# A pre-norm retention layer with experts: sums of states added in PSUM, and the orders of five engines redrawn

## The chip, the cores and the metric

The kernel runs on the eight cores of one Trainium2 chip. Each core computes two of sixteen sequences on its own; nothing is exchanged. The metric is the device time of the slowest core in microseconds. A core has five engines that run their own instruction lists and wait for each other through semaphores: PE (matmuls), DVE (vector), ACT (scalar), POOL (GpSimd, no access to PSUM) and SP (the queue that issues the transfers).

## What is computed

The reference, cut to what matters; `x` is (16, 512, 128) in float32, 16 heads of 8, 8 experts of which 2 count:

```python
def attn(x):                                   # x is layernorm(x)
    q, k, v = (x @ w.T for w in (wq, wk, wv))  # 16 heads of 8
    D = where(i >= j, gamma[h] ** (i - j), 0)
    y = (q @ k.T * D) @ v                      # no softmax
    mean, var = y.mean((tokens, d)), y.var((tokens, d))   # one of each per head and sequence
    y = (y - mean) * rsqrt(var + 1e-5) * gn_w + gn_b
    return y @ wo.T
def ffn(x):                                    # x is layernorm(x)
    top2 of softmax(x @ router_w) -> weights cw
    routed = sum_e cw[e] * silu(x @ w1[e]) @ w2[e]
    gate, up = split(x @ shared_gate_up)
    return routed + sigmoid(x @ shared_gate_w) * ((silu(gate) * up) @ shared_down)
x = x + attn(layernorm(x)); x = x + ffn(layernorm(x))
```

## The kernel before

A core has sequences s = 0, 1 of 512 tokens, in four tiles of 128 and two halves h (or p) of 256. Names with arguments below are the helper functions of the kernel; each engine's list is a sequence of such calls, written out by hand, and that order is what the change redraws.

For each half: DVE takes the mean and variance, POOL the power -1/2 (`rstd1`), DVE normalizes (`norm1`, L785, writes `xn`), PE transposes (`transpose_x`), ACT and DVE split the result into two float32r parts (`x_high`, `x_low` L746), and PE projects to q and k (`project_qk_high`, `project_qk_low`) and to k and v in the other layout (`project_kv`). DVE multiplies q and k by powers of gamma (`q_decay` L793, `keys_decay` L799, `tokens_decay` L815), and q is masked per head into `qbd` (`mask_q`: L578 on ACT, L444 on POOL, L806 on DVE; the tables MASK_ON_ACT and MASK_ON_POOL say who). ACT writes V into `vbd`, whose zeros are laid beforehand (`clear_v`: sequence 0 by POOL, 1 by ACT).

Attention is done in chunks of 64 tokens. `scores(s, p)` (L1204) gives the products within a chunk. They are multiplied by the causal mask either by DVE straight out of PSUM (`weigh_scores`, L821), or by POOL (L464), and then ACT first copies them out of PSUM (`raw_scores`); POOL_SCORES says which. What earlier chunks leave comes through states: `state_sums(s, p)` (L1220) sums v times k over full and half tiles into one PSUM bank `u`, `states(s, p)` on DVE turns these sums into the seven states `state_m` of a sequence, and `carried(s, p)` (L1246) applies them to q. `values(s, t)` (L1273) applies the weighed scores to V. The even and odd heads are put together (`even_heads` on ACT, `own_heads` L856 on DVE), the statistics go through DVE, a small matmul (`head_means`) and DVE (`gn_means` to `gn_epsilon` L887), POOL takes the power (`rstd_gn`), ACT normalizes (`gn_affine`, `group_norm`), PE multiplies by wo (`output`, L1289), and DVE adds the input (`residual`, L892). After the second layernorm (`norm2`, L918, writes `x2n`) PE transposes again (L1296), and the experts' part begins with `up_high(s)` (L1314). `logits`, `up_low`, eight `up`, and 24 or 28 groups of `down` (L1337) follow; DVE's `route` works out the weights, `combine` (DVE) and `weigh` (ACT) apply them, and POOL sums (`total`). w1 is split into two parts: `w1_high` on ACT, `w1_low(0)` and `w1_low(1)` (L456) on POOL, each half of the columns; `up_high(0)` needs both.

The eight PSUM banks are given out by a table, PSUM_PLAN: each bank has its list of uses, and `claim` makes PE wait until the previous use of that bank is freed by its reader (`freed`). So PE's order, the readers' orders and this table together set the waits.

These are the lines of the states before; the first is a product of all four sums with their decay, and the others add in SBUF:

```python
if p == 0:
    nc.vector.tensor_tensor(m[:, 0:4], u, state_decay[:, 0:4], ALU.mult)
    nc.vector.tensor_tensor(m[:, 2], m[:, 2], m[:, 1], ALU.add)
    nc.vector.scalar_tensor_tensor(m[:, 3], m[:, 1], tile_decay, m[:, 3], ALU.mult, ALU.add)
```

## Time and profile before

| | before |
|---|---|
| device time, three runs | 78.84, 80.23 and 80.71 us (median 80.23) |
| the profiled execution | 79.03 us, span of its slowest core 77.2 us (76.4 to 77.2) |
| busy, share of the span | PE 66.1 us (86%), DVE 58.9 (76%), ACT 40.6 (53%), POOL 36.7 (47%) |
| the chain that ended last | PE 61%, DVE 18%, DMA 7%, issue 5% |
| granted PE clock, mean of a core | 0.955 to 0.978 |

The span runs from the first to the last instruction of a core; 1.8 us of the device time lie around it. PE's clock is given as a share of its upper level, 2.4 GHz. "Idle before" is the time for which an engine had nothing to run ahead of a group, with the engine and line that released it. A busy share is an average over stages that have different limits, so the stages are read one by one.

### The profile page before, as it was taken

The page shows a single profiled execution, that of the slowest core. Times are in us where ns is not written, and L with a number is a line of the kernel's source. Part 1 is how long each engine was busy: PE and PEld are TensorE (multiplying, and loading weights), DVE is VectorE, ACT ScalarE, POOL GpSimd, SP SyncE. Part 2 cuts the span into 40 slices and gives each one's busy share as a digit, 9 for nine tenths or more (in the row PEclk, how much of TensorE's full clock was granted, in tenths as well). Part 3 has the DMA queues.
Part 4 walks back from the last instruction along what each step waited for, and adds up shares of the span by engine and source line. Part 5 has one row for each costly group of instructions (what it writes and reads, how often), then busy time and mean ns, then how long its engine had stood idle before and what let it go on. Part 6 is the DMA issues. An engine that isn't in the chain of part 4 may idle for free.

```text
span 77.2 us, 2206 instructions; the slowest of 8 cores (76.4 to 77.2 us)
## 1 busy us (share of the span) xinstructions
PE 66.1 (86%) x819; PEld 54.5 (71%) x819; DVE 58.9 (76%) x240; ACT 40.6 (53%) x109; POOL 36.7 (47%) x52
## 2 busy tenths in 40 slices
...
DMA packets 2730, 3.26 MB, mean 42 GB/s; under 512 B 544, under 2 KB 2464, under 8 KB 2720
## 3 DMA queue, kind: packets, MB, share of 16 engines
...
q8 instruction: 6, 0.10, 0.5%
...
## 4 chain that ended last, share of the span: by engine, by line
PE 61%; DVE 18%; DMA 7%; issue 5%; POOL 2%; ACT 2%; SPq 1%; POOLq 1%; ACTq 0%; DVEq 0%
PE bank L1337 19%; DMA wqkv<-in_wqkv 7%; PE bank L1146 7%; PE bank L1147 6%; PE bank L1148 6%; PE bank L1246 5%; PE bank L1273 4%; DVE x2n L918 3%; PE bank L1204 3%; PE bank L1289 3%; PE bank L1303 2%; PE bank L1220 2%; DVE state_m L835 2%; DVE xn L785 2%; PE bank L1314 1%
## 5 line engine op out<-in xcount | busy, mean ns | idle before, releaser
L1337 PEld LDWEIGHTS bank<-w,hh 128*128 128x128 f32 x144 | 17.2, 192 | 0.5
L1337 PE MATMUL bank<-w,hh 128*128 128x128 f32 x144 | 17.4, 275 | 0.0
L989 DVE SCALAR_TENSOR_TENSOR res<-bank,cw,res 128x128 f32<-128x128 f32 x24 | 8.3, 344 | 2.7 <-PE bank L1337 2.7
L464 POOL TENSOR_TENSOR sm<-sm,mats 128x512 f32<-128x512 f32 x8 | 10.0, 1276 | 0.1
L481 POOL TENSOR_TENSOR accs<-accs 128x256 f32<-128x256 f32 x7 | 5.1, 728 | 10.3 <-ACT accs L651 7.6
L643 ACT ACTIVATE hh<-bank 128x512 f32<-128x512 f32 x16 | 8.9, 610 | 0.3
L651 ACT ACTIVATE accs<-bank,cw 128x128 f32<-128x128 f32 x21 | 6.2, 368 | 4.8 <-PE bank L1337 4.8
L1246 PE MATMUL bank<-qt,state_m 64*64 64x128 f32 x56 | 4.6, 307 | 3.4 <-issue 2.1
L474 POOL TENSOR_TENSOR rs<-ve,mhalf 128x2 f32<-128x2 f32 x4 | 2.8, 701 | 9.6 <-DVE ve L911 9.6
L1146 PE MATMUL bank<-x2T_hi,w_hi 128*128 128x512 f32 x16 | 6.9, 428 | 0.0
L1246 PEld LDWEIGHTS bank<-qt,state_m 64*64 64x64 f32 x56 | 3.6, 151 | 4.6 <-issue 2.5
L1345 PE MATMUL bank<-idle_in 128*128 128x384 bf16 x19 | 5.8, 484 | 1.1 <-DVE idle_in L996 1.1
L578 ACT ACTIVATE qbd<-qt,mats 128x256 f32<-128x256 f32 x11 | 5.1, 499 | 2.5 <-DVE qt L793 2.4
L1147 PE MATMUL bank<-x2T_lo,w_hi 128*128 128x512 f32 x16 | 6.3, 395 | 0.0
L1148 PE MATMUL bank<-x2T_hi,w_lo 128*128 128x512 f32 x16 | 6.3, 394 | 0.0
L451 POOL TENSOR_TENSOR rs<-ve,mhalf 128x2 f32<-128x2 f32 (+1 forms) x3 | 2.4, 814 | 7.8 <-DVE ve L780 7.8
L989 DVE SCALAR_TENSOR_TENSOR accs<-bank,cw,accs 128x128 f32<-128x128 f32 x17 | 5.8, 343 | 0.0
L534 ACT ACTIVATE sm<-bank 128x512 f32<-128x512 f32 x8 | 4.6, 594 | 1.9 <-PE bank L1204 1.9
L821 DVE TENSOR_TENSOR sm<-bank,mats 128x512 f32<-128x512 f32 x8 | 5.1, 679 | 0.0
L1345 PEld LDWEIGHTS bank<-idle_in 128*128 128x128 bf16 x19 | 2.5, 136 | 3.4 <-issue 2.2
L1273 PE MATMUL bank<-sm,vbd 64*32 64x128 f32 x256 | 4.8, 274 | 0.0
L469 POOL TENSOR_TENSOR grs<-gve,mhalf 128x1 f32<-128x1 f32 x2 | 1.1, 565 | 7.5 <-DVE gve L887 7.5
...
## 6 DMA issues: line engine op xcount, KB each, us to landing
...
```

Source lines behind the costliest of these rows:

```text
L464: nc.gpsimd.tensor_tensor(weighed(s, p, g), weighed(s, p, g), rep(causal, 2 * HQ), ALU.mult).then_inc(pool_s, 1)
L481: nc.gpsimd.tensor_tensor(acc[:, 0:2, :], acc[:, 0:2, :], acc[:, 2:4, :], ALU.add).then_inc(pool_moe, 1)
L643: nc.scalar.activation(out, bank("up", s, n)[:, :], ACT.Silu).then_inc(act_silu, 1)
L651: nc.scalar.activation(accs[:, t % 2, n, :], tile(bank("down", s, t, 2), n), ACT.Copy, scale=cw[:, s, t, e:e + 1]).then_inc(act_moe, 1)
L989: nc.vector.scalar_tensor_tensor(acc, y, w, acc, ALU.mult, ALU.add).then_inc(dve_moe, 1)
L1146: nc.tensor.matmul(out, w_hi, x_hi, start=True, stop=False)
L1147: nc.tensor.matmul(out, w_hi, x_lo, start=False, stop=False)
L1148: return nc.tensor.matmul(out, w_lo, x_hi, start=False, stop=True)
L1246: nc.tensor.matmul(by_head(out), state_m[rows, s, n, :], rep(qt[rows, s, own:own + CHUNK], 2), start=start, stop=False, skip_group_check=True)
L1273: last = nc.tensor.matmul(by_head(bank("y", s, p, c)[rows, (t % 2) * PAIRED:(t % 2) * PAIRED + PAIRED]), vbd[keys, s, t, j, rows], weighed ...
L1337: mm = nc.tensor.matmul(tile(bank("down", s, t, g), n), tile(hh[:, s, e, :], t), tile(w2, e), start=True, stop=True)
L1345: nc.tensor.matmul(banks[WARM_BANK][:, 0:3 * P], idle_in[:, 0:P], idle_in[:], start=True, stop=True)
```

## The change

The states are now summed before they are multiplied. In `states(s, 0)` DVE adds the first tile's sum, which ACT has copied to SBUF as `tile_sum` (`first_sum`, new), to two of the four sums in PSUM, and multiplies all four by their decay in one instruction; a last copy keeps the sum of both tiles. `states(s, 1)` adds that to three sums in PSUM and multiplies. PE's `state_sums(s, 1)` has one more product (`add(2, 2)`), so that its slots hold running sums. `tile_decay` is no longer needed. `clear_v(1)` goes from ACT to POOL. `w1_low(1)` stands earlier on POOL, ahead of `w1_low(0)`. Who masks q and who weighs the scores changes in some places, and the orders of PE, DVE, ACT and POOL and the table of banks are redrawn throughout; the core of the diff:

```diff
 POOL_SCORES = (
-    (0, 0, 0), (0, 0, 1), (0, 1, 2), (0, 1, 3), (1, 0, 2), (1, 1, 0), (1, 1, 1), (1, 1, 2),
+    (0, 0, 1), (0, 0, 2), (0, 0, 3), (0, 1, 1), (1, 0, 0), (1, 0, 2), (1, 1, 2),
 )
...
 MASK_ON_POOL = (
-    (0, 1, 0), (0, 1, 2), (0, 1, 3), (1, 0, 3),
+    (0, 0, 2), (1, 1, 1),
 )
...
+            def first_sum(s):
+
+                act.wait_ge(pe_u, 2 * s + 1)
+                copy(tile_sum[:, s, 0], bank("u", s, 0)[:, CHUNK:2 * CHUNK]).then_inc(act_t0, 1)
...
                 if p == 0:
-                    nc.vector.tensor_tensor(m[:, 0:4], u, state_decay[:, 0:4], ALU.mult).then_inc(dve_sum, 1)
-                    dve.wait_ge(dve_sum, 3 * s + 1)
-                    nc.vector.tensor_tensor(m[:, 2], m[:, 2], m[:, 1], ALU.add)
-                    last = nc.vector.scalar_tensor_tensor(m[:, 3], m[:, 1], tile_decay, m[:, 3], ALU.mult, ALU.add)
+                    dve.wait_ge(act_t0, s + 1)
+                    nc.vector.tensor_tensor(u[:, 2:4], u[:, 2:4], rep(tile_sum[:, s, 0], 2), ALU.add).then_inc(dve_sum, 1)
+                    dve.wait_ge(dve_sum, 2 * s + 1)
+                    nc.vector.tensor_tensor(m[:, 0:4], u, state_decay[:, 0:4], ALU.mult)
+                    last = nc.vector.tensor_copy(tile_sum[:, s, 1], u[:, 3])
                 else:
-                    nc.vector.tensor_tensor(m[:, 4:7], u[:, 0:3], state_decay[:, 4:7], ALU.mult).then_inc(dve_sum, 1)
                     dve.wait_ge(dve_state, 2 * s + 1)
-                    dve.wait_ge(dve_sum, 3 * s + 2)
-                    nc.vector.scalar_tensor_tensor(m[:, 5], m[:, 3], tile_decay, m[:, 5], ALU.mult,
-                                                   ALU.add).then_inc(dve_sum, 1)
-                    nc.vector.tensor_tensor(m[:, 4], m[:, 4], m[:, 3], ALU.add)
-                    dve.wait_ge(dve_sum, 3 * s + 3)
-                    last = nc.vector.tensor_tensor(m[:, 6], m[:, 6], m[:, 5], ALU.add)
+                    nc.vector.tensor_tensor(u[:, 0:3], u[:, 0:3], rep(tile_sum[:, s, 1], 3), ALU.add).then_inc(dve_sum, 1)
+                    dve.wait_ge(dve_sum, 2 * s + 2)
+                    last = nc.vector.tensor_tensor(m[:, 4:7], u[:, 0:3], state_decay[:, 4:7], ALU.mult)
                 last.then_inc(dve_state, 1)
...
+                    add(2, 2, False, False, False)
                     last = add(2, 3, True, False, True)
```

The first place is DVE's list from the norm of sequence 1 to the end of `states(0, 0)`. Before:

```order
L785 TENSOR_SCALAR xn<-xin,mv,rs 128x128 [waits ln1_rstd]
L785 TENSOR_SCALAR xn<-xin,mv,rs 128x128
L815 TENSOR_TENSOR kt<-bank,mats 128x256 [waits act_v]
L821 TENSOR_TENSOR sm<-bank,mats 128x512 [waits pe_s] x2
L746 TENSOR_TENSOR xT_lo<-bank,xT_hi 128x2x128 [waits act_xhi] x2
L832 TENSOR_TENSOR state_m<-bank,state_decay 128x256 [waits pe_u,tables_loaded]
L834 TENSOR_TENSOR state_m<-state_m 128x64 [waits dve_sum]
L835 SCALAR_TENSOR_TENSOR state_m<-state_m,mats 128x64
```

And in the changed kernel, whose line numbers are a few lower:

```order
L783 TENSOR_SCALAR xn<-xin,mv,rs 128x128 [waits ln1_rstd]
L783 TENSOR_SCALAR xn<-xin,mv,rs 128x128
L804 TENSOR_SCALAR qbd<-qt,mats 128x256 [waits dve_q]
L797 TENSOR_TENSOR kT<-bank,mats 128x256 [waits pe_qk]
L744 TENSOR_TENSOR xT_lo<-bank,xT_hi 128x2x128 [waits act_xhi]
L831 TENSOR_TENSOR bank<-bank,tile_sum 128x128 [waits act_t0,pe_u,tables_loaded]
L833 TENSOR_TENSOR state_m<-bank,state_decay 128x256 [waits dve_sum]
L834 COPY tile_sum<-bank 128x64
L819 TENSOR_TENSOR sm<-bank,mats 128x512 [waits pe_s]
L813 TENSOR_TENSOR kt<-bank,mats 128x256 [waits act_v]
```

A mask from SBUF to SBUF (`qbd`, `mask_q(0, 1, 0)`) has come in ahead of the keys, only one weighing is left there, behind the states, and the additions on `state_m` are gone.

The second place is POOL's list from its first masks to the second layernorm. Before:

```order
L444 TENSOR_SCALAR qbd<-qt,mats 128x256 [waits dve_q] x3
L464 TENSOR_TENSOR sm<-sm,mats 128x512 [waits act_s,mats_loaded]
L464 TENSOR_TENSOR sm<-sm,mats 128x512 [waits act_s]
L444 TENSOR_SCALAR qbd<-qt,mats 128x256 [waits dve_q]
L464 TENSOR_TENSOR sm<-sm,mats 128x512 [waits act_s] x2
L456 TENSOR_TENSOR w_lo<-hh,w_hi 128x640 [waits act_w1hi]
L464 TENSOR_TENSOR sm<-sm,mats 128x512 [waits act_s]
L469 TENSOR_TENSOR grs<-gve,mhalf 128x1 [waits gn_var]
L464 TENSOR_TENSOR sm<-sm,mats 128x512 [waits act_s] x3
L474 TENSOR_TENSOR rs<-ve,mhalf 128x2 [waits ln2_var] x2
L456 TENSOR_TENSOR w_lo<-hh,w_hi 128x640 [waits act_w1hi]
```

And in the changed kernel:

```order
L445 TENSOR_SCALAR qbd<-qt,mats 128x256 [waits dve_q]
L452 TENSOR_TENSOR rs<-ve,mhalf 128x4 [waits ln1_var]
L465 TENSOR_TENSOR sm<-sm,mats 128x512 [waits act_s,mats_loaded]
L465 TENSOR_TENSOR sm<-sm,mats 128x512 [waits act_s] x2
L457 TENSOR_TENSOR w_lo<-hh,w_hi 128x640 [waits act_w1hi]
L465 TENSOR_TENSOR sm<-sm,mats 128x512 [waits act_s]
L457 TENSOR_TENSOR w_lo<-hh,w_hi 128x640 [waits act_w1hi]
L445 TENSOR_SCALAR qbd<-qt,mats 128x256 [waits dve_q]
L470 TENSOR_TENSOR grs<-gve,mhalf 128x1 [waits gn_var]
L465 TENSOR_TENSOR sm<-sm,mats 128x512 [waits act_s] x3
L475 TENSOR_TENSOR rs<-ve,mhalf 128x2 [waits ln2_var] x2
```

The second half of w1 (`w_lo`) has moved from behind the last `rs` to the middle of the list, and two masks are left of four.

The third place is PE's list between the first two `carried(0, *)` (L1246 before, L1243 in the changed kernel). Before:

```order
L1246 MATMUL bank<-qt,state_m 64x128 [waits dve_q,dve_state,dve_k]
L1246 MATMUL bank<-qt,state_m 64x128 x5
L1273 MATMUL bank<-sm,vbd 32x128 [waits pool_s,dve_s,act_v]
L1273 MATMUL bank<-sm,vbd 32x128 x31
L1204 MATMUL bank<-qbd,kT 64x256 [waits pool_mask,dve_mask,dve_state,act_mask,dve_k]
L1204 MATMUL bank<-qbd,kT 64x256 [waits act_s]
L1204 MATMUL bank<-qbd,kT 64x256 [waits dve_s]
L1204 MATMUL bank<-qbd,kT 64x256 [waits act_s]
L1204 MATMUL bank<-qbd,kT 64x256 x12
L1246 MATMUL bank<-qt,state_m 64x128 [waits dve_q,dve_s,dve_k,dve_state]
```

And in the changed kernel:

```order
L1243 MATMUL bank<-qt,state_m 64x128 [waits dve_s,dve_kt,dve_state,dve_q]
L1243 MATMUL bank<-qt,state_m 64x128 x5
L1152 MATMUL bank<-ident,xn 128x128 [waits dve_state,dve_xn]
L1152 MATMUL bank<-ident,xn 128x128
L1270 MATMUL bank<-sm,vbd 32x128 [waits pool_s,dve_s,act_v]
L1270 MATMUL bank<-sm,vbd 32x128 x31
L1163 MATMUL bank<-xT_hi,wqkv_hi 128x256 [waits act_s,act_xhi]
L1165 MATMUL bank<-xT_hi,wqkv_lo 128x256
L1163 MATMUL bank<-xT_hi,wqkv_hi 128x256
L1165 MATMUL bank<-xT_hi,wqkv_lo 128x256
L1243 MATMUL bank<-qt,state_m 64x128 [waits dve_k,dve_q,dve_s,dve_state]
```

`scores(1, 0)` has left this place, and the transpose and the first projections of sequence 1's second half have come in. The banks that `carried(0, 0)` claims are freed by a weighing and by the tokens (`dve_s`, `dve_kt`) where it waited for a key (`dve_k`).

## Rows read from the trace of the kernel before

**Rows 1.** Busy time by stage: stage, length, busy by engine, clock, DMA.

```profile
8.20:18.60 10.40, 8.88 (x132) 7.18 (x132) 9.92 (x32) 5.84 (x15) 6.40 (x7) 1.00 0.45 135
...
26.80:33.50 6.70, 4.25 (x47) 3.56 (x47) 5.68 (x13) 3.56 (x11) 4.25 (x4) 0.77 0.00 1
...
39.70:65.30 25.60, 25.60 (x172) 22.96 (x165) 19.58 (x107) 16.77 (x47) 6.91 (x12) 1.00 0.02 7
65.30:77.20 11.90, 8.07 (x73) 7.88 (x71) 6.77 (x25) 4.16 (x14) 7.38 (x14) 1.00 0.10 34
```

**Rows 2.** DVE timeline, 12 to 20 us: start, us, engine, line, operation, tiles.

```profile
12.19 1.28 DVE L785 TENSOR_SCALAR xn<-xin,mv,rs 128x128 f32<-128x128 f32 x4
...
13.71 1.27 DVE L821 TENSOR_TENSOR sm<-bank,mats 128x512 f32<-128x512 f32 x2
14.91 0.74 DVE L746 TENSOR_TENSOR xT_lo<-bank,xT_hi 128x256 fp32r<-128x256 f32 x2
15.57 0.41 DVE L832 TENSOR_TENSOR state_m<-bank,state_decay 128x256 f32<-128x256 f32 x1
16.02 0.49 DVE L834 TENSOR_TENSOR state_m<-state_m 128x64 f32<-128x64 f32 x1
16.43 1.31 DVE L835 SCALAR_TENSOR_TENSOR state_m<-state_m,mats 128x64 f32<-128x64 f32 x1
...
18.97 0.22 DVE L842 TENSOR_TENSOR state_m<-state_m 128x64 f32<-128x64 f32 x1
```

**Rows 3.** DVE timeline, 27 to 49 us.

```profile
27.32 0.15 DVE L887 TENSOR_SCALAR gve<-gvar 128x1 f32<-128x1 f32 x1
...
28.17 1.27 DVE L834 TENSOR_TENSOR state_m<-state_m 128x64 f32<-128x64 f32 x1
29.36 1.30 DVE L835 SCALAR_TENSOR_TENSOR state_m<-state_m,mats 128x64 f32<-128x64 f32 x1
...
33.49 0.42 DVE L892 TENSOR_TENSOR res<-bank,xin 128x256 f32<-128x256 f32 x1 [0.74 <-PE bank L1289]
...
36.31 2.35 DVE L918 TENSOR_SCALAR x2n<-res,mv,rs 128x128 f32<-128x128 f32 x4
...
48.84 0.59 DVE L918 TENSOR_SCALAR x2n<-res,mv,rs 128x128 f32<-128x128 f32 x2
```

**Rows 4.** POOL timeline, 15 to 39 us.

```profile
15.12 2.54 POOL L464 TENSOR_TENSOR sm<-sm,mats 128x512 f32<-128x512 f32 x2
...
27.55 0.57 POOL L469 TENSOR_TENSOR grs<-gve,mhalf 128x1 f32<-128x1 f32 x1 [2.75 <-DVE gve L887]
28.09 3.70 POOL L464 TENSOR_TENSOR sm<-sm,mats 128x512 f32<-128x512 f32 x3
...
36.76 1.57 POOL L456 TENSOR_TENSOR w_lo<-hh,w_hi 128x640 fp32r<-128x640 f32 x1
```

**Rows 5.** ACT timeline, 10 to 30 us.

```profile
10.53 1.71 ACT L578 ACTIVATE qbd<-qt,mats 128x256 f32<-128x256 f32 x4 [0.33 <-DVE qt L793]
...
13.55 0.60 ACT L534 ACTIVATE sm<-bank 128x512 f32<-128x512 f32 x1 [0.59 <-PE bank L1204]
...
29.20 0.60 ACT L609 ACTIVATE yn<-yh,gab 128x256 f32<-128x256 f32 x1
```

**Rows 6.** PE timeline, 12 to 40 us; in brackets the idle before.

```profile
12.38 1.12 PE L1204 MATMUL bank<-qbd,kT 32*64 32x256 f32 x32
...
18.66 0.87 PE L1246 MATMUL bank<-qt,state_m 64*64 64x128 f32 x12 [1.29 <-DVE qt L793]
...
30.76 1.54 PE L1246 MATMUL bank<-qt,state_m 64*64 64x128 f32 x12 [2.14 <-issue]
32.23 1.91 PE L1289 MATMUL bank<-wo,yn 128*128 128x128 f32 x8
...
38.72 0.44 PE L1296 MATMUL bank<-ident,x2n 128*128 128x128 f32 x2 [1.32 <-DVE x2n L918]
...
39.69 0.50 PE L1314 MATMUL bank<-x2T_hi,w_hi 128*128 128x512 f32 x1
```

More of the change, by code:

```diff
@@ L357, in v_cleared @@
         def v_cleared(s):
[L359 removed]
+            return pool_vclear, s + 1
         def gn_ready(s):
@@ L717, in _ @@
             silu(0, EXP + 6)
+            tanhs(0)
             silu(0, EXP + 7)
+            x2_high(1, 0)
+            x2_high(1, 1)
+            x2_whole(1, 0)
+            x2_whole(1, 1)
+            logits(1)
             weigh(0, 0)
-            x2_high(1, 0)
-            x2_whole(1, 0)
-            x2_high(1, 1)
+            silu(1, GATE)
             weigh(0, 1)
-            x2_whole(1, 1)
-            silu(1, GATE)
-            logits(1)
-            tanhs(1)
             silu(1, EXP + 0)
@@ L1001, in _ @@
             mean1(0, 1)
+            norm1(0, 0)
             var1(0, 1)
-            norm1(0, 0)
+            wqkv_low()
             norm1(0, 1)
-            wqkv_low()
             x_low(0, 0)
+            stats1(1, 0)
+            q_decay(0, 0)
             x_low(0, 1)
-            stats1(1, 0)
             stats1(1, 1)
-            q_decay(0, 0)
+            keys_decay(0, 0)
             mean1(1, 0)
             var1(1, 0)
+            q_decay(0, 1)
             tokens_decay(0, 0)
-            keys_decay(0, 0)
-            keys_decay(0, 1)
-            q_decay(0, 1)
+            tokens_decay(0, 1)
             norm1(1, 0)
             norm1(1, 1)
-            tokens_decay(0, 1)
-            weigh_scores(0, 0, 2)
-            weigh_scores(0, 0, 3)
+            mask_q(0, 1, 0)
+            keys_decay(0, 1)
             x_low(1, 0)
-            x_low(1, 1)
-            states(0, 0)
-            keys_decay(1, 0)
-            q_decay(1, 0)
-            states(0, 1)
-            mask_q(1, 0, 2)
-            weigh_scores(0, 1, 0)
-            weigh_scores(0, 1, 1)
+            states(0, 0)
+            weigh_scores(0, 0, 0)
+            tokens_decay(1, 0)
+            states(0, 1)
+            q_decay(1, 0)
+            keys_decay(1, 0)
+            weigh_scores(0, 1, 0)
+            weigh_scores(0, 1, 2)
+            x_low(1, 1)
+            weigh_scores(0, 1, 3)
+            own_heads(0, 0)
+            keys_decay(1, 1)
             q_decay(1, 1)
-            keys_decay(1, 1)
-            own_heads(0, 0)
             gn_stat(0, 0)
-            weigh_scores(1, 0, 0)
-            weigh_scores(1, 0, 1)
-            weigh_scores(1, 0, 3)
-            tokens_decay(1, 0)
             own_heads(0, 1)
@@ L1042, in _ @@
             gn_squares(0)
+            weigh_scores(1, 0, 1)
             gn_means(0)
@@ L1046, in _ @@
             tokens_decay(1, 1)
+            weigh_scores(1, 0, 3)
             states(1, 0)
+            weigh_scores(1, 1, 0)
+            weigh_scores(1, 1, 1)
+            residual(0, 0)
             states(1, 1)
-            weigh_scores(1, 1, 3)
-            residual(0, 0)
             stats2(0, 0)
@@ L1053, in _ @@
             mean2(0, 0)
+            stats2(0, 1)
             var2(0, 0)
-            stats2(0, 1)
             mean2(0, 1)
             var2(0, 1)
+            weigh_scores(1, 1, 3)
             own_heads(1, 0)
@@ L1067, in _ @@
             gn_squares(1)
+            route(0, 0)
             gn_means(1)
@@ L1070, in _ @@
             gn_epsilon(1)
-            route(0, 0)
             route(0, 1)
@@ L1119, in _ @@
             route(1, 12)
+            combine(0, 3, 0)
             route(1, 13)
+            combine(0, 3, 1)
             combine(1, 0, 0)
@@ L1380, in _ @@
             state_sums(1, 0)
+            scores(1, 1)
             state_sums(1, 1)
+            output(0, 0)
             carried(1, 0)
-            output(0, 0)
             output(0, 1)
```

195 lines of the change are left out of this document (89 added, 106 removed), and 8 rows, old and new, of the table PSUM_PLAN.

## The prediction, made before the changed kernel had run

> **What bounds the kernel now.** I read the busy time by stages first [rows 1]. From 39.7 to 65.3 us PE is busy for all 25.60 us, at a granted clock of 1.00, and what follows to the end (11.9 us) is the last sequence's products and their sums. Nothing there can get shorter unless its work shrinks. Ahead of it, from 26.8 to 33.5, PE is busy for 4.25 of 6.70 us only and at a clock of 0.77: that stretch is made of waits. So the question is when `up_high(0)` can start, now 39.69 [rows 6]; whatever comes off ahead of it should come off the end.
>
> The DVE rows say who is late. In `states(0, 0)` two instructions on 64 columns take 0.49 and 1.31 us [rows 2], in `states(1, 0)` 1.27 and 1.30 [rows 3]; the addition at 18.97 shows what such an instruction takes when nothing disturbs it, 0.22. Each long one has both inputs in SBUF and ends when a POOL TENSOR_TENSOR ends: POOL runs two from 15.12 to 17.66 and three from 28.09 to 31.79 [rows 4]. Instructions with an input in PSUM (`xT_lo<-bank` at 14.91) run on beside it at 0.37 each. The third of the four `x2n` is caught the same way: 2.35 us for four at 36.31 against 0.59 for two at 48.84, while POOL subtracts w1's second half from 36.76 [rows 3, 4]. The reader should see that PE waited for both: 2.14 us idle ahead of `carried(1, 0)` at 30.76, and 1.32 us ahead of the second transpose of x2 at 38.72 [rows 6].
>
> The Trainium skill, "SBUF — State Buffer", section "Who interferes with whom", says that a VectorE instruction with two SBUF inputs, or in a two-port mode, fully blocks against a GpSimd instruction that reads SBUF. The trace agrees, with 1.30 us against 0.22.
>
> **The change, by stages.** I follow the release of each stage with the durations of the rows.
>
> *Start to `carried(0, 0)`, now 18.66.* The clear of V's second half goes from ACT to POOL; neither has anything ready there, so nothing. `q_decay(0, 1)` ends near 12.2 as before (the next instruction starts at 12.19, [rows 2]). ACT then masks two heads at 0.43 each (four take 1.71) and copies the first raw scores in 0.60 [rows 5], so POOL's first product runs from about 13.7 to 15.0 (1.27 each, [rows 4]). DVE has its four `xn` (1.28, [rows 2]) behind the tokens from about 12.8, and comes to `mask_q(0, 1, 0)`, new on DVE, at 13.95: SBUF to SBUF, between the 0.32 of an `xn` and the 0.41 of 256 columns out of PSUM when undisturbed [rows 2], 0.35 taken, in the middle of POOL's product, so done at 15.15 and not at 14.3. **Here the change makes a stall of 0.9 us.** Behind it: keys and x_low 0.37 each to 15.9; `states(0, 0)`, which is now an addition of 128 columns (0.3), the product of 256 (0.41) and a copy of 64 (0.2), to 16.8; the weighing 0.64 (1.27 for two, [rows 2]) to 17.4; tokens 0.35. PE projects sequence 1, scores (0, 1) 16.9 to 17.95, and `carried(0, 0)` starts at 17.9, as its banks are freed by the weighing and the tokens and no longer by `q_decay(1, 0)`: **-0.7**. Without the old stall of 1.3 us (1.80 against 2 x 0.22) and the new one of 0.9 it would be more.
>
> *To `gn_epsilon(0)`, now ending at 27.47* [rows 3]. Between `carried(0, 0)` and `values(0, 3)` PE no longer has `scores(1, 0)` and `project_kv(1, 0)`; it has a transpose and the projections of (1, 1) instead. The scores are 32 matmuls, 1.12 us [rows 6]; I take the exchange at -0.9. One weighing (0.64) now stands ahead of `gn_means(0)`, partly in the wait for PE: **-0.8**, ending at 25.95.
>
> *To `residual(0, 0)`, now 33.49.* Before, 6.0 us: three DVE instructions to 30.66, two of them stalled (2.1 us too long), then `carried(1, 0)` 1.54 and half of `output(0, *)` ([rows 6]: 1.91 for both) at a low clock. After: from POOL's rstd at 27.55 to the end of the norm at 29.80 it took 2.25 [rows 4, 5], which gives 28.2; `first_sum(1)`, `mask_q(1, 1, 3)` and two raw scores stand ahead of it on ACT, 0.45 late; `output(0, 0)`, which now stands ahead of `carried(1, 0)`, 0.5 at full clock, and 0.2 to and from PE. I get 29.4, 3.45 us: **-2.6**. `first_sum` has no row; its bounds are the 0.2 of a 64-column DVE instruction and the 0.60 of ACT's 512 columns, and I take 0.3.
>
> *To `up_high(0)`, now 39.69.* From 33.49 to 36.31 DVE took 2.8 us for both residuals, their statistics and `own_heads(1, 0)` (0.4) [rows 3]. After 29.4 it has those, `states(1, 1)` 0.75 and `weigh_scores(1, 1, 3)` 0.64, and waits 0.3 for the second output, to 34.0 or so; then four `x2n` at 0.30 with POOL idle, since w1's second half was done near 20 us: 35.2; transpose and ACT's x2 0.7. `up_high(0)` at 35.85, 6.45 us against 6.2 [rows 6]: the 1.2 us of the stalled `x2n` are spent on the weighing and on `states(1, 1)`, which were ahead of the residual before: **+0.25**. `values(1, 3)` (0.6) moves ahead of the transposes, in PE's wait.
>
> *Dense part and tail.* 25.60 and 11.9 us again: the same matmuls, in another order. Nearest to a wait are `logits(1)`, whose `x2_whole(1, 1)` ends about when PE comes to it, and `combine(0, 1, 0)`, about 2 us ahead of the claim of its bank. PE has two more `add` (16 rows for 12 in `state_sums(s, 1)`, 0.2 us) in stretches where it waits.
>
> The additions in PSUM have no row. Below: 128 columns of `x2n` at 0.30, above: 0.41 of 256 columns. With both ends over four additions the sum moves by 0.3 us. The Trainium skill, "VectorE: DVE Perf Modes", section "The TRN2 errata — SBUF-src ops pay a fixed extra latency per instruction", charges a PSUM source 62 cycles more than an SBUF source, which speaks against this change and would by estimate cost 0.06 us on each addition, 0.3 us in all. It does not decide.
>
> Sum: -0.7 - 0.8 - 2.6 + 0.25 = **-3.85 us**. The profiled execution took 79.03 us (span 77.2, 1.8 around it), so 75.2 on its scale. The three runs shown lie at 78.84, 80.23 and 80.71; the mean of all four is 79.7, and 0.951 of that is 75.8. I forecast 75.8 us.
>
> **Rivals.**
> - *The gain is half given back (0.20).* The first of POOL's products catches the last `xn` too, and then `mask_q(0, 1, 0)` falls behind the second product: 1.27 us more. And the clock falls again from 26 to 33, since PE waits there for ACT's copies: `carried(1, 0)` at 1.54 instead of 0.87 and the output likewise, 1.3 us. Speaks for it: the order of `xn` and product is decided by 0.2 us. Against: an idle of 1.29 us ahead of 18.66 left the clock at 1.00 ([rows 1, 6]). Gain 1.3 to 2.6: 77.1 to 78.4 us.
> - *No change (0.12).* The stalled DVE instructions only filled a wait for something else, say the raw scores, ACT's queue being longer by two copies and two masks. Then the stages after `gn_epsilon(0)` keep their 6.0 us; gain under 1.5: 78.2 to 80.
> - *Slower (0.04).* The dense part breaks: `route(1, 0)` now stands ahead of the `combine`s of sequence 0 on DVE and waits for `logits(1)`, and PE's claims wait for those `combine`s. It decides once `logits(1)` comes some 6 us late (2 us of slack, 3.85 of gain); 82 us. PE's `logits(1)` also moves up in its order, which speaks against.
> - *More gain (0.09).* POOL's product starts after the mask: 0.9 us less, and the dense part closes up: 74.5 us.
>
> **How the numbers follow.** Forecast 0.55, gain 3.0 to 4.6: 75.0 to 76.7. The range reaches to the case above and, below, to the far end of the first rival: 74.3 to 78.6; outside lie the slower case, most of "no change" and little more. About 2% is what a measurement of this kernel can tell from no change. Faster by over 2%: 0.55 + 0.09 + 0.18 of the first rival = 0.82. Within 2%: 0.02 + 0.11 = 0.13. Slower: 0.05.
>
> **What would show it.** Right: no instruction of `states` over 0.5 us; one DVE `qbd` near 14 us of 1.1 us or more; `carried(0, 0)` near 17.9; PE's clock near 1.00 from 26 to 33; all `x2n` at 0.34; `up_high(0)` near 35.9 with 37.5 us behind it. Wrong: a `tile_sum` copy or an addition in PSUM of over 1 us; a low clock in the wait; PE idle after `up_high(0)`.

## The result and the profile after

| | before | after |
|---|---|---|
| device time, median (lowest to highest) | 79.82 us (78.67 to 81.26, 10 runs) | 75.54 us (75.33 to 75.95, 10 runs) |
| the profiled execution | 79.03 us, span 77.2 | 75.83 us, span 73.7 (72.8 to 73.7 over the cores) |
| busy, share of the span | PE 66.1 us (86%), DVE 58.9 (76%), ACT 40.6 (53%), POOL 36.7 (47%) | PE 65.2 (88%), DVE 55.1 (75%), ACT 40.7 (55%), POOL 34.7 (47%) |
| granted PE clock, mean of a core | 0.955 to 0.978 | 0.988 to 1.00 |

The ratio is 0.956, with a 95% interval of 0.953 to 0.959: faster. The ten times also lie closer together, 0.6 us apart where before they were 2.6 us apart. Medians here are of all executions, while ratios and their intervals leave out those in which one die was slower than the other at a lower clock or whose time was over 1.5% above the fastest, as the profiled executions of experiments 3, 4 and 7 were.

The busy time by stage of the changed kernel (stage, length, then busy time of PE, its weight load, DVE, ACT and POOL, then clock and DMA), against [rows 1]:

```profile
8.20:18.60 10.40, 10.12 (x148) 7.84 (x146) 9.66 (x34) 7.44 (x20) 6.02 (x6) 1.00 0.47 135
26.80:33.50 6.70, 6.69 (x160) 5.25 (x156) 5.53 (x23) 3.69 (x12) 4.44 (x5) 1.00 0.01 4
...
36.00:61.60 25.60, 25.48 (x162) 22.76 (x163) 20.32 (x108) 17.08 (x46) 6.06 (x10) 1.00 0.02 7
```

The stretch from 26.8 to 33.5 us, in which PE was busy for 4.25 us at a clock of 0.77, is now full, 6.69 of 6.70 us, at 1.00. The dense part has kept its 25.5 us, and starts 3.6 us earlier. These are DVE's rows that answer to [rows 2, 3] (start, us, engine, line, operation, tiles, and in brackets the idle time before and what ended it):

```profile
12.48 1.12 DVE L783 TENSOR_SCALAR xn<-xin,mv,rs 128x128 f32<-128x128 f32 x4
13.52 1.37 DVE L804 TENSOR_SCALAR qbd<-qt,mats 128x256 f32<-128x256 f32 x1
...
15.47 0.28 DVE L831 TENSOR_TENSOR bank<-bank,tile_sum 128x128 f32<-128x128 f32 x1
15.79 0.42 DVE L833 TENSOR_TENSOR state_m<-bank,state_decay 128x256 f32<-128x256 f32 x1
16.13 0.21 DVE L834 COPY tile_sum<-bank 128x64 f32<-128x64 f32 x1
...
17.50 0.36 DVE L837 TENSOR_TENSOR bank<-bank,tile_sum 128x192 f32<-128x192 f32 x1
...
25.93 0.15 DVE L882 TENSOR_SCALAR gve<-gvar 128x1 f32<-128x1 f32 x1
...
27.66 0.30 DVE L831 TENSOR_TENSOR bank<-bank,tile_sum 128x128 f32<-128x128 f32 x1 [0.64 <-ACT tile_sum L533]
...
30.17 0.42 DVE L887 TENSOR_TENSOR res<-bank,xin 128x256 f32<-128x256 f32 x1 [0.43 <-PE bank L1286]
...
33.99 1.11 DVE L913 TENSOR_SCALAR x2n<-res,mv,rs 128x128 f32<-128x128 f32 x4
```

And POOL's, which answer to [rows 4]:

```profile
13.47 3.81 POOL L465 TENSOR_TENSOR sm<-sm,mats 128x512 f32<-128x512 f32 x3 [1.02 <-ACT sm L533]
18.36 1.57 POOL L457 TENSOR_TENSOR w_lo<-hh,w_hi 128x640 fp32r<-128x640 f32 x1 [1.09 <-ACT w_hi L533]
...
21.12 1.58 POOL L457 TENSOR_TENSOR w_lo<-hh,w_hi 128x640 fp32r<-128x640 f32 x1
...
26.71 2.50 POOL L465 TENSOR_TENSOR sm<-sm,mats 128x512 f32<-128x512 f32 x2
```

The additions at 15.47 and 27.66 lie beside a POOL product, as the old ones did, and are not held up: 0.28 and 0.30 us, with one input in PSUM. The mask at 13.52, from SBUF to SBUF, is: it ends 0.15 us after the first of the three products from 13.47. The `x2n` stand alone, as both halves of w1 are done at 22.7. PE's rows, against [rows 6]:

```profile
17.80 0.87 PE L1243 MATMUL bank<-qt,state_m 64*64 64x128 f32 x12
...
23.27 1.12 PE L1200 MATMUL bank<-qbd,kT 32*64 32x256 f32 x32
...
26.45 0.83 PE L1216 MATMUL bank<-vbd,kt 128*64 128x64 f32 x16 [1.04 <-DVE kt L813]
27.29 1.12 PE L1200 MATMUL bank<-qbd,kT 32*64 32x256 f32 x32
...
29.39 0.74 PE L1286 MATMUL bank<-wo,yn 128*128 128x128 f32 x4
...
36.12 0.47 PE L1311 MATMUL bank<-x2T_hi,w_hi 128*128 128x512 f32 x1 [0.52 <-ACT x2T_hi L533]
```

The waits of 2.14 and 1.32 us are gone. One of 1.04 us has come in at 26.45, ahead of `state_sums(1, 0)`; here are ACT's rows at that place:

```profile
25.37 0.45 ACT L533 ACTIVATE vbd<-bank 128x128 f32<-128x128 f32 x2 [1.38 <-PE bank L1144]
25.70 1.09 ACT L533 ACTIVATE sm<-bank 128x512 f32<-128x512 f32 x2
...
27.33 0.23 ACT L533 ACTIVATE tile_sum<-bank 128x64 f32<-128x64 f32 x1
```

The row at 23.27 is `scores(1, 0)`, and the one at 27.29 is `scores(1, 1)`. PE's wait is put down to DVE's `kt`. But the `kt` that ended then, at 26.41, is that of the second half, which `state_sums(1, 0)` does not read; its own tokens were ready at 17.58. What it also waits for is a bank: it claims the bank that `raw_scores(1, 0, 0)` frees, and that copy, the first of the two at 25.70, stands on ACT behind `keep_v(1, 1)`, for which ACT itself waited 1.38 us.

### The profile page after: what moved, and what is told of

Read it like the earlier page. It is cut to its first block, busy times and chain, and to the rows that moved or that the text cites. A ratio compares the mean times of both kernels' runs of the same rounds, so it can differ in the third digit from the quotient of the medians.

```text
span 73.7 us, 2221 instructions; the slowest of 8 cores (72.8 to 73.7 us)
## 1 busy us (share of the span) xinstructions
PE 65.2 (88%) x827; PEld 53.6 (73%) x827; DVE 55.1 (75%) x237; ACT 40.7 (55%) x111; POOL 34.7 (47%) x50
## 4 chain that ended last, share of the span: by engine, by line
PE 70%; DVE 11%; DMA 7%; ACT 3%; issue 2%; POOL 2%; SPq 1%; POOLq 1%; ACTq 0%
PE bank L1334 20%; DMA wqkv<-in_wqkv 7%; PE bank L1142 7%; PE bank L1143 6%; PE bank L1144 6%; PE bank L1243 5%; PE bank L1270 4%; PE bank L1286 3%; PE bank L1200 3%; PE bank L1216 3%; PE bank L1300 2%; PE bank L1172 2%; PE bank L1311 2%; PE bank L1163 2%; DVE kt L813 1%
## 5 line engine op out<-in xcount | busy, mean ns | idle before, releaser
L465 POOL TENSOR_TENSOR sm<-sm,mats 128x512 f32<-128x512 f32 x7 | 8.9, 1285 | 1.5 <-ACT sm L533 1.5
L569 ACT ACTIVATE qbd<-qt,mats 128x256 f32<-128x256 f32 x13 | 6.0, 506 | 1.9 <-DVE qt L791 1.9
L819 DVE TENSOR_TENSOR sm<-bank,mats 128x512 f32<-128x512 f32 x9 | 6.0, 682 | 0.0
L1342 PE MATMUL bank<-idle_in 128*128 128x384 bf16 x19 | 4.9, 426 | 1.1 <-DVE idle_in L991 1.1
L1216 PE MATMUL bank<-vbd,kt 128*64 128x64 f32 (+1 forms) x64 | 3.9, 238 | 1.0 <-DVE kt L813 1.0
L1216 PEld LDWEIGHTS bank<-vbd,kt 128*64 128x64 f32 (+1 forms) x64 | 2.8, 134 | 2.6 <-ACT vbd L533 1.1
L1200 PE MATMUL bank<-qbd,kT 32*64 32x256 f32 x128 | 4.5, 386 | 0.0
L1270 PEld LDWEIGHTS bank<-sm,vbd 64*32 64x32 f32 x256 | 3.6, 105 | 0.7 <-issue 0.5
```

Of the source, the lines that this page charges most:

```text
L465: nc.gpsimd.tensor_tensor(weighed(s, p, g), weighed(s, p, g), rep(causal, 2 * HQ), ALU.mult).then_inc(pool_s, 1)
L1200: last = nc.tensor.matmul(by_head(out), kT[rows, s, own], qbd[rows, s, :, own], start=True, stop=True)
L1216: ins = nc.tensor.matmul(out.rearrange("p (q j d) -> p q j d", q=2, j=PAIRS), kt[keys, s, n, rows], diag_of(s, n, r, half), start=start, s ...
L1270: last = nc.tensor.matmul(by_head(bank("y", s, p, c)[rows, (t % 2) * PAIRED:(t % 2) * PAIRED + PAIRED]), vbd[keys, s, t, j, rows], weighed ...
L1342: nc.tensor.matmul(banks[WARM_BANK][:, 0:3 * P], idle_in[:, 0:P], idle_in[:], start=True, stop=True)
```

## The experiments

The kernel before ran beside each of them. Its median was 79.8 us beside experiments 1, 3, 6 and 7, 79.6 beside 4, 5, 9 and 10, and 80.4 beside 2, 8, 11 and 12, so kernels of different groups are compared by their ratios where there are any.

The question of the first nine is what brings the 4.3 us: the states, w1's place, the orders, or the clock. Experiments 1 and 4 to 8 fill this table of medians, and 2, 3 and 9 ask about the clock. `P` is the states in PSUM with `first_sum` and the additional product, `W` the move of `w1_low(1)` on POOL ahead of the statistics of sequence 0.

| | neither | P | W | both |
|---|---|---|---|---|
| orders and banks of before | 79.6 to 80.4 | 78.47 | 78.96 | **74.25** |
| redrawn orders and banks | 81.56 | 80.24 | 82.85 | 75.54 |

**1. Before, with the states in PSUM alone.** The edit is the part of the diff on `states`, `first_sum` and `add(2, 2)`; on ACT:

```diff
             x_high(1, 1)
+            first_sum(0)
             raw_scores(0, 0, 1)
...
             raw_scores(1, 1, 1)
+            first_sum(1)
             raw_scores(1, 1, 2)
```

> The kernel before with the states summed in PSUM and nothing else of the change: first_sum on ACT, the additions and the copy on DVE, the extra product on PE; orders, banks and w1_low stay. Port theory (DVE's additions on state_m were blocked by POOL's products, and PE waited for them): no instruction of states over 0.5 us, carried(0, 0) about 1.2 us earlier, carried(1, 0) without its 2.1 us wait and at full clock, residual(0, 0) near 30.5 where it was at 33.5; the stalled x2n stays. About 76.2 us on the scale of 79.0, a ratio near 0.965. Order theory (the stalls filled waits for something else, and the redrawn orders made the gain): ratio 0.985 to 1.0.

Measured: 78.47 us (77.78 to 79.01, 4 runs), 2 us more than the port theory's 76.2. The stage did more than was expected of it: in core 1 no instruction of `states` took over 0.42 us, PE had no wait ahead of `carried(1, 0)`, and from the end of `gn_epsilon(0)` to `residual(0, 0)` it was 3.29 us (25.51 to 28.80), where it had been 6.02. But then the cores went apart: in the profiled execution six have a span of 72.5 to 73.5 us at a clock of 0.988 or more, two (2 and 5) of 76.0 and 75.6 us at 0.955. The same wait is in all of them. Core 1, stretches and the wait ahead of the second transpose of x2:

```profile
33.50:40.00 6.50, 5.98 (x61) 4.91 (x62) 5.12 (x32) 2.92 (x10) 0.68 (x2) 1.00 0.01 3
40.00:50.00 10.00, 10.00 (x74) 9.30 (x73) 8.21 (x41) 7.65 (x21) 2.35 (x4) 1.00 0.00 0
```

```profile
34.02 0.44 PE L1303 MATMUL bank<-ident,x2n 128*128 128x128 f32 x2 [1.31 <-DVE x2n L924]
```

Core 2 of the same execution:

```profile
33.50:40.00 6.50, 5.67 (x51) 4.78 (x52) 3.36 (x14) 1.91 (x6) 0.43 (x1) 0.66 0.01 3
40.00:50.00 10.00, 10.00 (x54) 8.64 (x55) 6.80 (x46) 6.62 (x16) 1.96 (x3) 0.88 0.00 0
```

```profile
34.33 0.44 PE L1303 MATMUL bank<-ident,x2n 128*128 128x128 f32 x2 [1.31 <-DVE x2n L924]
```

The wait is 1.31 us in both. Behind it one core keeps its clock, and the other ran at its lower level for part of the dense stage: 74 matmul records against 54 in the same ten microseconds. In each of the four executions at least one core is at 0.955 or below, and the metric takes the slowest of eight. What decides which core's clock falls is not shown.

**2. The same with six idle products in that wait.** Six matmuls of 384 columns on data that nothing uses, in the bank that the transpose is to write:

```diff
             def transpose_x2(s, h):
-                pe.wait_ge(dve_x2n, 2 * s + h + 1)
                 claim("x2", s, h)
+                if (s, h) == (0, 1):
+                    for _ in range(6):
+                        nc.tensor.matmul(bank("x2", s, h)[:, 0:3 * P], idle_in[:, 0:P], idle_in[:], start=True, stop=True)
+                pe.wait_ge(dve_x2n, 2 * s + h + 1)
```

> The kernel before with only the states in PSUM (w1_low(1) stays behind the second rstd2), plus six products of 384 columns on idle data that PE runs in the 1.3 us in which it waits for the second half of x2n. Nothing is computed less; DVE's x2n stays stalled (some norm2 over 1.5 us). Theory A (what the 1.3 us cost in some cores is the clock that falls behind them): every core keeps a granted clock of 0.98 or more, the spread of spans of 3.5 us that the kernel without these products had shrinks to under 1.5 us, and the time falls from 78.5 us to 75.3 to 76.0 us. Theory B (the difference between cores comes from something else, as transfers or the banks): spans stay spread, 78 to 79 us.

Measured: 76.02 us (75.55 to 76.95), ratio 0.956 (0.949 to 0.964). In the profiled execution all eight clocks were at 0.987 or more, with spans of 72.5 to 73.5 us; of the 32 cores of the four executions one was lower, at 0.977. PE's rows of core 7:

```profile
33.30 0.41 PE L1306 MATMUL bank<-ident,x2n 128*128 128x128 f32 x2 [0.19 <-DVE x2n L924]
33.54 1.14 PE L1303 MATMUL bank<-idle_in 128*128 128x384 bf16 x6
34.97 0.44 PE L1306 MATMUL bank<-ident,x2n 128*128 128x128 f32 x2 [0.29 <-DVE x2n L924]
```

Work that does nothing took 2.5 us off the median (2.0 us over the executions that the ratios count), and the stalled `x2n` are still there. Theory A stands: what the wait cost was the clock behind it.

**3. Before, with ten idle products ahead of `carried(1, 0)` and the states left in SBUF.**

```diff
+                if (s, p) == (1, 0):
+                    claim("y", s, p, 0)
+                    for _ in range(10):
+                        nc.tensor.matmul(bank("y", s, p, 0)[:, 0:3 * P], idle_in[:, 0:P], idle_in[:], start=True, stop=True)
                 pe.wait_ge(dve_q, 2 * s + p + 1)
```

> The kernel before with ten dummy matmuls of 384 columns into the bank that carried(1, 0) has claimed, ahead of its wait for the states, so that PE does not idle there. It computes the same. Clock theory (1.4 us of the stage before residual(0, 0) were the low clock: carried(1, 0) 1.54 instead of 0.87 us, the first half of output(0) 1.17 instead of 0.5): clock 1.00 from 28.6 to 33.5, residual(0, 0) about 1.3 us earlier, ratio near 0.984. Rival: the clock falls anyway or the time is hidden behind DVE; ratio 0.995 to 1.005.

Measured: 81.59 us, ratio 1.027 (1.016 to 1.037): slower, which neither expectation had, though the interval does not settle whether by 2%. On the slowest core of the profiled execution (core 3) the first of two waits was bridged and the clock stayed at 1.00 from 26.8 to 33.5, but it fell after the second, into the dense part:

```profile
26.80:33.50 6.70, 6.04 (x116) 4.57 (x118) 6.49 (x18) 3.16 (x11) 4.14 (x4) 1.00 0.02 4
...
40.00:50.00 10.00, 10.00 (x36) 8.37 (x36) 3.28 (x24) 5.70 (x15) 0.56 (x1) 0.61 0.00 0
```

In the execution of 81.47 us seven cores have 75.2 to 77.3 us at 0.978 or more, and core 2 has 79.7 us at 0.957. In [rows 1] the low clock lay where PE waited anyway; here it lies where PE never waits. Bridging one of two waits can cost more than it gives.

**4. Before, with w1 moved alone.**

```diff
             weigh_scores(1, 0, 2)
+            w1_low(1)
             rstd_gn(0)
...
             rstd2(0, 1)
-            w1_low(1)
```

> The kernel before with w1_low(1) placed earlier on POOL, ahead of rstd_gn(0), and nothing else. Port theory: the four x2n take 1.1 us instead of 2.35, up_high(0) starts 1.2 us earlier, the low clock near 31 us stays where it was: ratio 0.98 to 0.987. Rival (the time was hidden): 0.995 to 1.005.

Measured: 78.96 us, ratio 0.994 (0.990 to 0.998). No `x2n` was over 0.35 us, so its 1.2 us are gone, and half a microsecond is left of them. PE still waited 2.14 us ahead of `carried(1, 0)`, as in [rows 6], and the clock still fell: in the eight executions that the ratio counts, all cores but one have 0.955 to 0.978, as in the kernel before, with spans of 74.3 to 77.5 us. I had expected 0.98 to 0.987.

**5. Before, with both edits of 1 and 4 together,** and nothing else.

> The kernel before with the states in PSUM and w1_low(1) placed in POOL's wait ahead of rstd_gn(0); the other orders and the banks stay as before. Cause taken from the two runs before it: residual(0, 0) started at 28.8 us with the states in PSUM alone, and only the 1.31 us idle of PE ahead of the second transpose of x2 was left, after which the clock fell in some cores. If the port stalls and this idle are the whole of it: x2n 1.1 us for four, idle under 0.5, clock 1.00 in all cores, spans 71.5 to 72.5, 73.5 to 74.5 us, ratio 0.92 to 0.935, better than the changed kernel. Rival (the redrawn orders carry the gain or keep the clock): 75.5 us or more, ratio 0.955 or above.

Measured: **74.25 us** (74.14 to 74.58), ratio 0.934 (0.930 to 0.938). This beats the changed kernel. The spans are 71.7 to 72.3 us, the clocks 0.987 or more. In core 1 these DVE and PE rows stand where [rows 3, 6] had the residual, the stalled `x2n`, the waits and `up_high(0)`:

```profile
26.37 0.15 DVE L893 TENSOR_SCALAR gve<-gvar 128x1 f32<-128x1 f32 x1
...
29.80 0.42 DVE L898 TENSOR_TENSOR res<-bank,xin 128x256 f32<-128x256 f32 x1 [0.32 <-PE bank L1296]
...
32.62 1.11 DVE L924 TENSOR_SCALAR x2n<-res,mv,rs 128x128 f32<-128x128 f32 x4
```

```profile
34.75 0.50 PE L1321 MATMUL bank<-x2T_hi,w_hi 128*128 128x512 f32 x1
```

`up_high(0)` starts at 34.75, against 36.12 in the changed kernel, and 37.55 us stand behind it against 37.58. So the lead of the old orders (1.3 us between the medians, 1.4 between these two cores) lies ahead of `up_high(0)`, and the tail is a draw.

**6. The changed kernel with the states in SBUF as before.**

```diff
-                    dve.wait_ge(act_t0, s + 1)
-                    nc.vector.tensor_tensor(u[:, 2:4], u[:, 2:4], rep(tile_sum[:, s, 0], 2), ALU.add).then_inc(dve_sum, 1)
...
+                    nc.vector.tensor_tensor(m[:, 0:4], u, state_decay[:, 0:4], ALU.mult).then_inc(dve_sum, 1)
+                    dve.wait_ge(dve_sum, 3 * s + 1)
+                    nc.vector.tensor_tensor(m[:, 2], m[:, 2], m[:, 1], ALU.add)
+                    last = nc.vector.scalar_tensor_tensor(m[:, 3], m[:, 1], tile_decay, m[:, 3], ALU.mult, ALU.add)
...
```

> The changed kernel with the states computed as before, in SBUF: no first_sum, no tile_sum, no extra product; its orders and banks stay. Port theory: the additions meet POOL's products again, from 15.8 us (the third product ends near 17.3) and from 28 us (a product ends near 29.2), 1.0 to 1.5 us each time, and part of it reaches up_high(0): 76.5 to 77.8 us, ratio 0.970 to 0.985 to before. Order theory: PE is busy at those places, so nothing is lost: 75.3 to 75.9, ratio 0.955 to 0.960.

Measured: 82.85 us, ratio 1.039 (1.029 to 1.050), slower than before and outside both expectations. In core 7 POOL runs three products from 13.59 to 17.41 us and then, from 18.49 to 22.78, half of w1, a product and the other half of w1 without a gap. DVE's rows there:

```profile
18.80 1.33 DVE L836 SCALAR_TENSOR_TENSOR state_m<-state_m,mats 128x64 f32<-128x64 f32 x1
20.05 1.30 DVE L838 TENSOR_TENSOR state_m<-state_m 128x64 f32<-128x64 f32 x1
21.27 1.59 DVE L840 TENSOR_TENSOR state_m<-state_m 128x64 f32<-128x64 f32 x1
```

```profile
23.00 0.66 PE L1153 MATMUL bank<-ident,xn 128*128 128x128 f32 x2 [3.55 <-DVE state_m L840]
```

Three additions, of 0.22 to 0.28 us where nothing holds them, took as long as a POOL instruction each, one after the other, and PE stood for 3.55 us, with a clock of 0.73 from 18.6 to 26.8. So w1's new place suits only the new states: with the old ones it puts three POOL instructions beside the additions.

**7. The changed kernel with w1 put back.**

```diff
             weigh_scores(0, 0, 3)
-            w1_low(1)
             weigh_scores(0, 1, 1)
...
             rstd2(0, 1)
+            w1_low(1)
```

> The changed kernel with w1_low(1) put back behind rstd2(0, 1) on POOL. Port theory: POOL subtracts from about 34.1 to 35.7 us, the last x2n wait for its end, x2n takes 2.0 to 2.4 us for four where it took 1.1, up_high(0) starts 0.7 to 1.2 us later and the whole ends so much later: ratio 0.965 to 0.972. Rival (the x2n come through before POOL's subtraction starts, since it waits for the same rstd): under 0.3 us, ratio 0.956 to 0.960.

Measured: 80.24 us, as slow as the kernel before, where 0.965 to 0.972 was expected; the missing term was the clock. The `x2n` took 2.50 us for four, and of two cores with the same wait ahead of the transposes (1.13 and 1.10 us), core 1 kept a clock of 1.00 from 39 to 45 us and had a span of 75.5, and core 4 had

```profile
39.00:45.00 6.00, 6.00 (x19) 5.13 (x20) 2.96 (x22) 2.54 (x8) 0.56 (x1) 0.50 0.01 3
```

and a span of 78.4. The execution of 80.37 us has four cores (0, 3, 5, 6) at 78.1 to 78.6 us and a clock of 0.956 or 0.957, and four (1, 2, 4, 7) at 74.4 to 74.9 us and 0.998 or more, and nothing in between.

**8. Both undone,** the edits of 6 and 7 together, so that only the redrawn orders and banks are left.

> The changed kernel with its orders and banks, but with the states summed in SBUF as before and w1_low(1) back behind the second rstd2: what the redrawn orders are worth without the two edits. Theory A (the orders and banks bring nothing of their own, and suit the old states worse than the old orders did): slower than before, 82 to 86 us, with PE idle over 3 us ahead of carried(0,1)'s successors behind states on DVE, and x2n stalled. Theory B (the redrawn orders are a good part of the gain): 78 us or less.

Measured: 81.56 us (81.06 to 82.55), no ratio; the kernel before took 80.35 beside it. That is just under theory A's 82 to 86 and far from theory B's 78. Without the two edits the redrawn orders are no faster, rather slower by about 1 us, and again the cores fall in two sets: 75.1 to 77.0 us at 0.992 and above, 78.7 to 79.3 us at 0.957.

**9. The changed kernel with w1 put back and eight idle products ahead of the transposes of x2.** As in experiment 2, with `(s, h) == (0, 0)` and eight products.

> The changed kernel with w1_low(1) put back behind rstd2(0, 1), and eight dummy matmuls of 384 columns into the claimed bank ahead of the wait for x2n, so that PE does not idle there; the result is the same. Clock theory: of the 4.7 us that putting w1_low(1) back cost, some 1.7 are DVE's stall, as in the cores whose clock held (75.1 to 75.5), and 2.7 are the clock that fell in the dense part: here all cores hold it, 77.0 to 77.8 us, ratio 0.97 to 0.98. Rival (the clock has nothing to do with the idle): about 80 us again.

Measured: 77.38 us, ratio 0.973 (0.967 to 0.978). In the profiled execution every core held 0.990 or more, in the others 0.987, and the `x2n` were as stalled as before (at 34.43, 2.52 us for four). Of the 4.7 us that w1's old place cost in these orders, 2.9 come back with the idle products: that was the clock. The other 1.8 us go with the stall: from `residual(0, 0)` to `up_high(0)` it is 7.42 us (30.61 to 38.03) in place of 5.95.

The last three runs ask about single waits of the changed kernel. **10. The mask ahead of the norm, one norm moved.**

```diff
-            norm1(1, 0)
-            norm1(1, 1)
             mask_q(0, 1, 0)
+            norm1(1, 0)
...
             states(0, 1)
+            norm1(1, 1)
             q_decay(1, 0)
```

> The changed kernel with mask_q(0, 1, 0) ahead of norm1(1, 0) on DVE and norm1(1, 1) behind states(0, 1), so that neither stands in POOL's products. By the prediction the stall of 0.9 us is on the path: DVE's qbd takes 0.35 us, carried(0, 0) and all behind it up to 0.9 us earlier, 74.7 to 75.0 us. Rival, from the profile after (PE idles for 0.28 us only between 11.4 and 18.6 us): PE is the bound there, 0.3 us or nothing: 75.2 to 75.6.

Measured: 77.11 us, ratio 0.970 (0.963 to 0.977), outside both. The mask's stall was gone, but the norm that I had moved out of its way ran into w1 on POOL, and PE waited for it:

```profile
12.27 0.74 DVE L813 TENSOR_TENSOR kt<-bank,mats 128x256 f32<-128x256 f32 x2
12.93 0.34 DVE L804 TENSOR_SCALAR qbd<-qt,mats 128x256 f32<-128x256 f32 x1
...
18.27 1.82 DVE L783 TENSOR_SCALAR xn<-xin,mv,rs 128x128 f32<-128x128 f32 x2
```

```profile
17.90 0.87 PE L1243 MATMUL bank<-qt,state_m 64*64 64x128 f32 x12
20.14 0.44 PE L1152 MATMUL bank<-ident,xn 128*128 128x128 f32 x2 [1.36 <-DVE xn L783]
```

The total does not answer the question, but these rows do. Ahead of `carried(0, 0)` no DVE instruction was held any more, and from the two `kt` to `carried(0, 0)` it is 5.63 us (12.27 to 17.90), against 5.99 in the changed kernel (11.81 to 17.80). Without the mask's stall it comes 0.36 us earlier, and PE has no idle of note in between. The next one tries it without moving a norm. **11. The mask ahead of both norms.**

```diff
+            mask_q(0, 1, 0)
             norm1(1, 0)
             norm1(1, 1)
-            mask_q(0, 1, 0)
```

> The changed kernel with mask_q(0,1,0) on DVE ahead of norm1(1,0) and norm1(1,1), which both stay directly behind it. The mask then runs before POOL's products begin at 13.47 us. Theory A (the mask's stall of 0.9 us holds up carried(0,0)): the mask takes 0.35 us, states(0,0) and carried(0,0) come 0.8 us earlier (near 17.0 us), time 74.7 to 75.0 us. Theory B (carried(0,0) stands behind PE's own list, which has only 0.28 us of idle there, or the stall moves to the norm): carried(0,0) stays within 0.3 us of 17.8, time 75.3 to 75.8 us.

Measured: 76.09 us, ratio 0.959 (0.955 to 0.963), no gain, and 0.3 us above theory B's range. Core 3, DVE and PE:

```profile
12.42 0.75 DVE L813 TENSOR_TENSOR kt<-bank,mats 128x256 f32<-128x256 f32 x2
13.08 0.35 DVE L804 TENSOR_SCALAR qbd<-qt,mats 128x256 f32<-128x256 f32 x1
13.34 2.09 DVE L783 TENSOR_SCALAR xn<-xin,mv,rs 128x128 f32<-128x128 f32 x4
```

```profile
18.31 0.87 PE L1243 MATMUL bank<-qt,state_m 64*64 64x128 f32 x12
```

The mask takes 0.35 us in place of 1.37, and the last of the four `xn` now meets the product: 2.09 us for four in place of 1.12. From these `kt` to `carried(0, 0)` it is 5.89 us, 0.10 less than in the changed kernel. Here the stall on DVE passed to the instruction of this kind that ran when POOL started.

**12. ACT's raw scores ahead of `keep_v(1, 1)`.**

```diff
-            keep_v(1, 1)
             raw_scores(1, 0, 0)
             raw_scores(1, 0, 2)
+            keep_v(1, 1)
```

> The changed kernel with ACT's raw_scores(1,0,0) and (1,0,2) ahead of keep_v(1,1). Theory A (state_sums(1,0) waits 1.04 us for the bank that raw_scores(1,0,0) frees): it starts near 25.8 us in place of 26.45, residual(0,0) and up_high(0) come 0.3 to 0.6 us earlier, and the time is 75.0 to 75.3 us. Theory B (it waits for the tokens kt, that end at 26.41): nothing moves there, and the time stays at 75.4 to 75.7 us. If keep_v(1,1), now some 1 us later, holds up state_sums(1,1), a new wait takes the place of the old one: 75.5 to 76 us.

Measured: 75.08 us (74.78 to 75.47), ratio 0.946 (0.942 to 0.951). PE, ACT and DVE rows of core 2:

```profile
25.78 0.83 PE L1216 MATMUL bank<-vbd,kt 128*64 128x64 f32 x16
...
29.66 0.87 PE L1243 MATMUL bank<-qt,state_m 64*64 64x128 f32 x12
```

```profile
24.89 1.09 ACT L533 ACTIVATE sm<-bank 128x512 f32<-128x512 f32 x2 [0.46 <-PE bank L1200]
25.86 0.46 ACT L533 ACTIVATE vbd<-bank 128x128 f32<-128x128 f32 x2
```

```profile
26.44 0.41 DVE L813 TENSOR_TENSOR kt<-bank,mats 128x256 f32<-128x256 f32 x1
```

The wait ahead of `state_sums(1, 0)` is gone, and that `kt` now runs 0.66 us after `state_sums(1, 0)` has started, so it was never what PE waited for. From `carried(0, 0)` to `carried(1, 0)` it is 11.41 us (18.25 to 29.66), against 12.26 (17.80 to 30.06). So the changed kernel's 1.04 us of idle were ACT's order, whatever name the wait had. Of the lead of experiment 5, 1.3 us by medians and 0.022 by ratios, moving these two lines gives back 0.46 us by medians and 0.010 by ratios, between a third and a half. The same change on top of experiment 5, which has no such wait, was not tried.

## Why the prediction was right

Its steps, against the profiled execution:

| | forecast | measured |
|---|---|---|
| `carried(0, 0)` starts | 17.9 (-0.7) | 17.80 (-0.86) |
| `gn_epsilon(0)` ends | 25.95 (-0.8) | 26.08 (-0.53) |
| `residual(0, 0)` starts | 29.4 (-2.6) | 30.17 (-1.93) |
| `up_high(0)` starts | 35.85 (+0.25) | 36.12 (-0.25) |
| from there to the end | 37.5 (0) | 37.58 (+0.07) |
| sum | -3.85 | -3.50 |

- **The mechanism held.** No addition in `states` was over 0.4 us, all `x2n` were 0.34, the clock was 1.00 where it had been 0.77. Experiment 1 shows the first half by itself (the stage to the residual 2.7 us shorter, its wait gone), and experiments 1, 4 and 5 that the two edits carry all of the gain: in the old orders, with nothing else changed, they give 0.934.
- **The prices in PSUM.** An addition of 128 columns took 0.28 and 0.30 us, of 192 columns 0.36; 0.3 was taken. `first_sum` took 0.21 and 0.23 us, at the lower bound of 0.2; 0.3 was taken. The Trainium skill's charge on a PSUM source ("VectorE: DVE Perf Modes", "The TRN2 errata — SBUF-src ops pay a fixed extra latency per instruction") can be read neither way from these rows: 64 columns from SBUF took 0.22 us [rows 2], 128 with PSUM 0.28, and no addition of one size was undisturbed at both places.
- **The new stall was there, and cost less than it was priced.** The prediction put the mask's end at 15.15 (measured 14.89) and priced the stall at 0.9 us, in the text and in the rival of more gain. Experiment 10 takes it away, and `carried(0, 0)` comes 0.36 us earlier, not 0.9: PE's own list was full, 10.12 of 10.40 us from 8.2 to 18.6, and set the rest. Experiment 11 only hands the stall to the norm, so it does not price it.
- **The step to `residual(0, 0)` was too large by 0.67 us.** It is made of small terms: POOL's power starts 0.09 us behind `gn_epsilon(0)`, for which nothing was counted; from there to the end of the norm (29.13) it is 2.96 us for 2.70; PE comes to `output(0, 0)` at 29.39, 0.26 us behind the norm; and its four matmuls and the way to DVE take 0.78 for 0.7. Behind the second and the third is a wait that I didn't foresee, the bank of `raw_scores(1, 0, 0)` behind `keep_v(1, 1)`. Experiment 12 takes it out: from POOL's power to the end of the norm it is then 2.00 us, PE comes to `output(0, 0)` 0.83 us sooner after `gn_epsilon(0)`, and the whole step takes 3.25 us for 4.09.
- **The next step was too small by 0.5 us.** It took 5.95 us where 6.45 were worked out. From the residual to the first `x2n` it is 3.82 us for 4.49: `states(1, 1)` and the weighing do come on top, with 1.26 us for 1.39, but the wait of 0.3 us for the second output is not there, and the rest takes 2.56 for 2.8. From the `x2n` to `up_high(0)` it is 2.13 us for 1.85. That w1's second half was done at 22.7 and not near 20 made no difference, as both are long before the `x2n`.
- **What the orders do was read wrongly.** The first two terms, -0.7 and -0.8, were put down in good part to the orders: other banks for `carried(0, 0)`, no `scores(1, 0)` in between. The table says the opposite: with both edits the redrawn orders are 1.3 us slower than the old ones, and without them about 1 us. The second term, which measured -0.53, was also put down to the wrong scores: PE still runs `scores(1, 0)` ahead of the statistics, at 23.27 us, and what has moved behind them is `scores(1, 1)`, 1.12 us at 27.29. In the old orders with both edits `gn_epsilon(0)` ends at 26.52 us, only 0.44 later than in the changed kernel, and the next two stages are shorter, 3.28 us to the residual for 4.09 and 4.95 us to `up_high(0)` for 5.95. The redrawn orders reach `gn_epsilon(0)` sooner by leaving work behind it, `scores(1, 1)` among it, and are later at `up_high(0)`; how much of that is these scores and how much the wait of experiment 12 was not measured apart.
- **The clock was worth more than its row.** I priced it at two groups of PE running at half speed, 1.3 us. Experiments 2 and 9 give 2.5 and 2.9 us for it, where the wait is the last one ahead of the dense part.
- **The total** came within 0.3 us of the median in part by luck, through errors that cancel. Within the sum one step was too large by 0.67 us and another too small by 0.5. Outside it, the sum on the profile's own scale was 75.2 us, 0.35 us of it missed by the sum, and 0.3 since 2.1 us lie around the span after the change where 1.8 lay before. Setting it against the mean of all four runs shown moved it up to 75.8, which happened to make that good. The rival in which half is given back needed the last `xn` caught by POOL's product and a second fall of the clock from 26 to 33. The four `xn` took 1.12 us, so none was caught, though the product started 0.13 us before they ended; and with 6.69 of 6.70 us busy there was nothing for the clock to follow.
